# Five joints of a two-block workspace-attention kernel rewritten: first tile, A scratch, B order, block end, last two tiles

### What does this kernel compute?

```python
# stage 1: per channel, forward and backward scans along time
ek = exp(min(k, 30)); ekv = ek * v             # k = v = fside
nf, df = scan(a*decay + ekv), scan(b*decay + ek)   # nb, db: the same, reversed
euk = exp(min(u + k, 30))
x = sigmoid(r) * (nf + nb - ekv + euk*v) / max(df + db - ek + euk, 1e-8) * (0.8 + 0.2*tf)
for _ in range(2):                             # the two blocks
    logits = rms(x, norm_pre_w) @ compete_w.T + compete_b
    vals, idx = top_k(logits over time, 4)     # for each of 16 slots
    ws = rms(ws + softmax(vals) @ gathered(x @ write_w.T + write_b), norm_post_w)
    kk, vv = ws @ wk.T + bk, ws @ wv.T + bv    # 16 slots, 16 heads of 64
    att = softmax((x @ wq.T + bq) . kk / 8)
    x = rms(x + (att . vv) @ out_proj_w.T + out_proj_b, norm_post_w)
return x_input + x
```

### What does the change do?

- First tile: ScalarE exponentiates the first `ek` ahead of the small constants, GpSimd multiplies the first `ekv` ahead of capping the second k and the first r, VectorE makes `product(0)` after the first halves, and the constants that only the heads use are made in the last iteration.
- A's scratch holds each partition's two sequences side by side. The first tile's x is loaded ahead of the fourth B group's store, and the bias of sequence 1 behind all of them. VectorE's last copy to the staging buffer follows its first B group.
- End of block one: ScalarE and VectorE take the last tiles' steps in another order, the last transposed tile goes to `y`, two plain multiplications that nothing reads are added on TensorE, and one weight load moves from this tail to the second head.
- Second tail: VectorE adds the input to the last two tiles in place of GpSimd, and the last tile runs in halves, each stored by itself.

The diff, cut to its core; `logits_natural`, `residual`, `norm`, `expo`, `next_square`, `next_norm`, `logit_parts`, `logit_columns`, `columns` and `att_rows` hold the old steps under names.

```diff
-        A_d = nc.dram_tensor("A_scratch", [B, HP, P, NC * 32], fp32).ap()
+        A_d = nc.dram_tensor("A_scratch", [HP, P, B - 2, NC * 32], fp32).ap()
...
         decay2 = banks[3][:, 512:512 + NT]
+        small = banks[3][:, 512 + NT:512 + NT + 32]
+        decay_ps = banks[3][:, 512 + NT + 32:512 + 2 * NT + 32]
...
-            step(nc.vector.memset(base[0:32, 1:2], 0.25))
-            step(nc.vector.memset(base[32:64, 1:2], 2.0 * T + 0.25))
...
-            step(nc.vector.tensor_tensor(decay2, decay[:], decay[:], ALU.mult))
+            step(nc.vector.tensor_tensor(decay_ps.rearrange("p (b c) -> p b c", b=B),
+                                         wcol[:].rearrange("p (b c) -> p b c", b=B), half, ALU.mult))
+            step(nc.vector.tensor_tensor(decay2, decay[:], decay_ps, ALU.mult))
             step(nc.vector.tensor_copy(gain[:], g4))
 
-            step(nc.vector.memset(base[64:96, 1:2], 4.0 * T + 0.25))
-            step(nc.vector.memset(base[96:P, 1:2], 6.0 * T + 0.25))
+        def head_constants_dve(dve):
             dve.wait_ge(c_id, 4)
+            for q in range(B):
+                nc.vector.memset(base[32 * q:32 * q + 32, 1:2], 2.0 * T * q + 0.25).then_inc(hc_base, 1)
...
-            step(nc.vector.tensor_reduce(base[:, 0:1], quarters[:, :, S:32], AXXY, ALU.add))
-            step(nc.vector.tensor_tensor(base[:, 0:1], base[:, 0:1], base[:, 1:2], ALU.add))
+            nc.vector.tensor_reduce(base[:, 0:1], quarters[:, :, S:32], AXXY, ALU.add).then_inc(hc_base, 1)
+            dve.wait_ge(hc_base, B + 1)
+            nc.vector.tensor_tensor(base[:, 0:1], base[:, 0:1], base[:, 1:2], ALU.add).then_inc(hc_dup, 1)
             for h in range(2):
-                step(nc.vector.tensor_copy(dup[:, :, h, :], quarters[:, :, 0:S]))
+                nc.vector.tensor_copy(dup[:, :, h, :], quarters[:, :, 0:S]).then_inc(hc_dup, 1)
 
...
             nc.scalar.activation(wcol[:], wcol[:], ACT.Exp, scale=-1.0).then_inc(c_act, 1)
-            act.wait_ge(c_dve, 8)
+            act.wait_ge(kc_ok, 1)
+            nc.scalar.activation(ek[0], ek[0], ACT.Exp).then_inc(ek_ok, 1)
+            act.wait_ge(c_dve, 6)
             nc.scalar.activation(small[:, 4:8], small[:, 0:4], ACT.Exp, scale=-1.0).then_inc(c_act, 1)
...
-                        wait(act, kc_ok, i + 1)
-                        nc.scalar.activation(ek[i % 2], ek[i % 2], ACT.Exp).then_inc(ek_ok, 1)
-                        if i == 0:
-                            act.wait_ge(c_dve, 16)
+                        if i > 0:
+                            wait(act, kc_ok, i + 1)
+                            nc.scalar.activation(ek[i % 2], ek[i % 2], ACT.Exp).then_inc(ek_ok, 1)
+                        else:
+                            act.wait_ge(c_dve, 12)
...
-                product(0)
...
+                        if n == 0:
+                            product(0)
...
+                    if n == NT:
+                        head_constants_dve(dve)
...
+                cap_k(0, 0)
+                product_k(0, 0)
+                cap_k(1, 1)
+                cap_r(0, 0)
+                for i in range(1, NT + 2):
...
-                    if i < NT:
-                        wait(pool, k_in[p], (i // 2 + 1) * 16)
-                        wait(pool, prek_ok, 2 * (i - 1))
-                        wait(pool, ekv_ok, i - 1)
-                        nc.gpsimd.tensor_scalar(ek[p], kbuf[p], EXP_MAX, None, ALU.min).then_inc(kc_ok, 1)
+                    if 1 < i < NT:
+                        cap_k(i, p)
...
-                        r = rbuf[i % 3]
-                        wait(pool, er_raw, i + 1)
-                        nc.gpsimd.tensor_scalar(r, r, ER_CAP, None, ALU.min).then_inc(er_ok, 1)
-                        wait(pool, ek_ok, i + 1)
-                        wait(pool, prev_ok, 2 * i)
-                        nc.gpsimd.tensor_tensor(ekv, ek[p], kbuf[p], ALU.mult).then_inc(ekv_ok, 1)
+                        cap_r(i, p)
+                        product_k(i, p)
...
+                    else:
+                        sp.wait_ge(x1T_out, 16 * NT)
+                        first_piece(sp, 1, 2)
...
-                        sp.dma_start(A_d[2:B, i, :, :].rearrange("b p x -> p b x"),
-                                     stageA[i % NA].rearrange("p (b x) -> p b x", b=2)).then_inc(st_a[i % NA], 16)
+                        sp.dma_start(A_d[i, :, :, :].rearrange("p b x -> p (b x)"), stageA[i % NA])\
+                            .then_inc(st_a[i % NA], 16)
                     sp.wait_ge(st_s, 32)
                     load_bias(sp, t, 0)
+                    sp.wait_ge(x0_out if t == 0 else x1T_out, 16 * NT)
                     for g, (k, b) in enumerate(groups):
+                        if g == 3:
+                            sp.wait_ge(grp_ps, 4)
+                            for m in range(2):
+                                load_x(sp, t, 0, m, m, m)
                         if b >= 2:
                             wait_group(sp, g)
                             sp.dma_start(Bm_d[b, k, :, :], stageB[k, b]).then_inc(b_out[t][k, b], 16)
-                        if g == 3:
-                            load_bias(sp, t, 1)
-                            sp.wait_ge(grp_ps, 4)
-                            sp.wait_ge(x0_out if t == 0 else x1T_out, 16 * NT)
-                            for m in range(2):
-                                load_x(sp, t, 0, m, m, m)
+                    load_bias(sp, t, 1)
...
+                def copy_stage(eng, copy, i):
+
+                    done, ps = ev_d if i % 2 else ev_a, prod(i)
+                    new = ps[:, :].rearrange("p (c b r) -> p b c r", c=NC, b=B)
                     wait(eng, st_a[i % NA], 16 * (i // NA))
                     copy(stageA[i % NA].rearrange("p (b c r) -> p b c r", b=2, c=NC), new[:, 2:B, :, :])\
                         .then_inc(done, 1)
@@ -807,7 +838,8 @@
...
-                        copy_product(dve, nc.vector.tensor_copy, i)
+                        copy_home(dve, nc.vector.tensor_copy, i)
+                        if i < HP - 1:
+                            copy_stage(dve, nc.vector.tensor_copy, i)
...
+                        if g == 1:
+                            copy_stage(dve, nc.vector.tensor_copy, HP - 1)
...
-                            sp.dma_start(x1T_d[m, :, :], x1T).then_inc(x1T_out, 16)
+                            sp.dma_start(x1T_d[m, :, :], x1T if m < NT - 1 else y).then_inc(x1T_out, 16)
+                        elif isinstance(m, int) and m == NT - 2:
+                            sp.wait_ge(last_fin, 1)
+                            sp.dma_start(out[m, :, :], x1s[p]).then_inc(x1_out[p], 16)
+                        elif isinstance(m, int) and m == NT - 1:
+                            for h in range(2):
+                                half = slice(CH * h, CH * h + CH)
+                                sp.wait_ge(last_fin, h + 2)
+                                sp.dma_start(out[m, :, half], x1s[p][:, half]).then_inc(x1_out[p], 16)
                         else:
...
-                        first_piece(sp, 1, 2)
...
+                            if m == NT:
+                                wait(pe, bias_ok, NT)
+                                for _ in range(2):
+                                    nc.tensor.matmul(banks[0][:, 0:512], ident[:], xres[:, 0, 0:4, :],
+                                                     start=True, stop=True)
...
+                            if not first and isinstance(m, int) and m == NT - 1:
                                 for h in range(2):
                                     cols = slice(512 * h, 512 * h + 512)
-                                    last = nc.tensor.matmul(ps_o[:, cols], attT[:, k * P:(k + 1) * P],
-                                                            Bmat[k][:, i, cols], start=(k == 0), stop=(k == 1),
-                                                            skip_group_check=True)
-                            last.then_inc(o_ps, 1)
+                                    for k in range(2):
+                                        last = nc.tensor.matmul(ps_o[:, cols], attT[:, k * P:(k + 1) * P],
+                                                                Bmat[k][:, i, cols], start=(k == 0), stop=(k == 1),
+                                                                skip_group_check=True)
+                                    last.then_inc(last_o, 1)
+                            else:
+                                for k in range(2):
+                                    for h in range(2):
+                                        cols = slice(512 * h, 512 * h + 512)
+                                        last = nc.tensor.matmul(ps_o[:, cols], attT[:, k * P:(k + 1) * P],
+                                                                Bmat[k][:, i, cols], start=(k == 0), stop=(k == 1),
+                                                                skip_group_check=True)
+                                last.then_inc(o_ps, 1)
...
```

(195 more changed lines are left out.)

46 lines of the change are left out of this document (4 added, 42 removed).

### What does the profiler show before the change?

How to read it: one execution, slowest core, us unless ns; L and a number is a source line. 1 busy time by engine, 2 the same in 40 slices (tenths; PEclk the granted TensorE clock), 3 DMA queues, 4 the chain that set the end, 5 groups by cost and what they waited for, 6 DMA issues and landing times. The chain is left out here.

```text
span 1071.5 us, 14810 instructions
## 1 busy us (share of the span) xinstructions
PE 1007.6 (94%) x4972; PEld 571.2 (53%) x4972; DVE 724.6 (68%) x1004; ACT 574.9 (54%) x960; POOL 458.7 (43%) x214
## 2 busy tenths in 40 slices
PE   1999999999999989899999999998898999999995
PEld 0444444444444435466666666665353666666663
DVE  5999999999999732345555555554332566766664
ACT  3888888888898611235555555556112233233332
POOL 7899999999999410001111111111100133323333
PEclk9999999999999999999999999999899999999999
DMA  4456565666656689844466575645698566868664
GB/s 142 158 175 217 162 217 172 212 181 188 205 174 200 209 282 375 300 148 177 176 230 210 185 239 188 237 173 210 227 371 302 186 210 239 285 232 296 219 217 157
DMA packets 129886, 232.55 MB, mean 217 GB/s; under 512 B 8705, under 2 KB 83585, under 8 KB 129825
## 3 DMA queue, kind: packets, MB, share of 16 engines
q1 hardware_dynamic: 126880, 221.27, 61.1%
q10 hardware_dynamic: 2304, 8.39, 1.9%
q0 software_dynamic: 640, 2.10, 0.7%
HBM read 139.45 MB, written 92.28 MB: 216 GB/s over the span
## 5 line engine op out<-in xcount | busy, mean ns | idle before, releaser
L1045 PE MATMUL bank<-work 128*128 128x256 f32 (+1 forms) x992 | 237.0, 382 | 0.9 <-PEq L598 0.9
L1074 PE MATMUL bank<-work 128*128 128x512 f32 (+1 forms) x512 | 230.3, 592 | 2.1 <-ACT work L1174 1.3
L1045 PEld LDWEIGHTS bank<-work 128*128 128x128 f32 x992 | 181.3, 190 | 35.7 <-issue 16.5
L1224 POOL COPY xres<-work 128x1024 f32<-128x1024 f32 x32 | 33.4, 1043 | 326.6 <-DVE work L1156 326.6
L1234 POOL TENSOR_TENSOR work<-work 128x1024 f32<-128x1024 f32 x32 | 75.5, 2360 | 227.6 <-DVE work L1156 222.9
L453 PE MATMUL bank<-work,ident 128*128 128x512 f32 x256 | 126.9, 619 | 24.1 <-DVE work L368 22.7
L1074 PEld LDWEIGHTS bank<-work 128*128 128x128 f32 x512 | 97.1, 190 | 97.6 <-issue 91.8
L1107 DVE TENSOR_TENSOR work<-bank,sbias 128x256 f32<-128x256 f32 x64 | 27.2, 425 | 167.5 <-PE bank L1045 142.9
L438 POOL TENSOR_TENSOR work<-work 128x1024 f32<-128x1024 f32 x32 | 85.2, 2663 | 22.6 <-DVE work L360 8.2
L432 POOL TENSOR_SCALAR work<-work 128x1024 f32<-128x1024 f32 x32 | 89.1, 2785 | 4.0 <-DMA work<-in_kT 1.4
L453 PEld LDWEIGHTS bank<-work,ident 128*128 128x128 f32 x256 | 44.1, 191 | 87.2 <-issue 59.5
(11 more groups left out here) (161 smaller groups left out, 1569.3 us busy)
## 6 DMA issues: line engine op xcount, KB each, us to landing
work<-in_kT SPq DMA_DIRECT2D x32, 512.0 KB, 3.6
work<-in_xT SPq DMA_DIRECT2D x32, 512.0 KB, 3.9
x0T_scratch<-work SPq DMA_DIRECT2D x32, 512.0 KB, 3.3
x_natural_scratch<-xres SPq DMA_DIRECT2D x32, 512.0 KB, 5.1
work<-x0T_scratch SPq DMA_DIRECT2D x32, 512.0 KB, 4.6
x_natural_scratch<-work SPq DMA_DIRECT2D x32, 512.0 KB, 3.3
x1T_scratch<-work SPq DMA_DIRECT2D x32, 512.0 KB, 2.8
work<-x1T_scratch SPq DMA_DIRECT2D x32, 512.0 KB, 5.0
```

Of the source, the lines that this page charges most:

```text
L1045: last = nc.tensor.matmul(ps_s[p], xTb[p][:, c, :], Amat[:, i, :, c * 32:c * 32 + 32], start=(c == 0), stop=(c == NC - 1))
L1074: last = nc.tensor.matmul(ps_o[:, cols], attT[:, k * P:(k + 1) * P], Bmat[k][:, i, cols], start=(k == 0), stop=(k == 1), skip_group_check= ...
```

### What were the times without the change?

| what | value |
|---|---|
| median of three runs | 1074.88 us (1074.87 to 1079.17) |
| the profiled execution, and its span | 1073.17 us, 1071.5 us |
| PE busy | 1007.6 us (94%) |
| DVE busy | 724.6 us (68%) |
| ACT busy | 574.9 us (54%) |
| POOL busy | 458.7 us (43%) |
| DMA | 129886 packets, 232.55 MB, mean 217 GB/s |

### What was predicted before the run?

The prediction took VectorE and GpSimd, almost never idle, to bound stage 1, and waits the ends of the heads; 3.5 + 3 + 6 + 3 = 15.5 us, a little off for contention, gave 1060.5 us, range 1056 to 1067 us.

### Faster or slower?

Faster: a run takes 1.6% less time than it did.

The changed kernel takes 1058.97 us (median of four runs, 1057.75 to 1061.63); the kernel before took 1076.12 us beside it. The ratio is 0.9838 (95% interval 0.9814 to 0.9863), some 17 us less. The profiled execution took 1058.57 us with a span of 1056.7 us, 14.8 us shorter than before.

The account below looks back on a forecast made before the run.

Parts of the forecast that it names:

- Stage 1: Start of the kernel: the first `ekv` almost 5 us earlier reaches the stage's end, GpSimd gaining less than VectorE; 3.5 us.
- End of block one: Last tile of block one: residual ahead of the logits step returns about 1.9 us, shorter ScalarE way perhaps one more; 3 us.
- Ends of the heads: End of each of two heads: longer pieces in A's scratch and earlier x load shorten VectorE's and TensorE's waits; 3 us each.
- Last two tiles: Last tile, residual to end of last addition: halves and addition fused on VectorE make 6.7 us about 3.7 us; 3 us.
- The slower end: Second head: moved weight load lands late, stalls projections; stage 1 falls back, transfers take heads' gain; 1081 us, chance 0.03 slower.

### Why the prediction held as a sum and failed in some steps

The main cause of the measured 17 us is the end of the two heads, and in it the place of the first tile's x loads. With those loads (and the one bias load that moved with them) put back behind the fourth B group's store the kernel took 1069.66 us in place of 1058.97 us, and TensorE waited up to 3.50 us for x. From the first B group on TensorE to the first scores 19.77 and 19.29 us then passed, as in the kernel before (19.82 and 19.74 us), in place of 15.40 and 15.28 us. What was left of the gain, some 6.5 us, is about what stage 1 (3.0 us) and the last two tiles (3.2 us) gave in that run. In the profiled executions of the change the ends of the two heads became 3.65 and 3.78 us shorter, stage 1 4.30 us, the last two tiles 3.23 us. No run put stage 1 or the last two tiles back alone: for these two the cause is read from the timelines.

- **Stage 1, forecast 3.5 us, measured 4.30 us in the profiles.** The forecast said that an earlier first `ekv` would carry to the end of the stage, because VectorE and GpSimd are almost never idle there, and that GpSimd would limit the gain. The first half holds: before, VectorE was busy for 322.7 us of the 325 us from 25 to 350 us, and 3.8 us were won at the first scan and 4.3 us at the row index. The second does not: GpSimd's second product came only 1.8 us sooner (20.85 us, before 22.65 us), but VectorE's second tile was already 4.1 us ahead. The six further runs all kept stage 1 and reached that index at 379.5 to 380.4 us, so 2.6 to 4.3 us is what the traces bear out.
- **End of block one, forecast 3 us, measured none.** This is the step that failed. The chain of ScalarE, VectorE and TensorE did become shorter, by 2.9 us. The forecast took its end for the start of the next head. It isn't: all engines enter the next block together, and SyncE came last, with a weight load that waited for the last natural store, issued at 738.98 us, to land. Before, SyncE's last load had gone out at 755.27 us, 0.4 us ahead of the last logits copy, so a shorter chain alone could win little. In the change the last natural store went out 1.4 us sooner behind the last bias addition (16.0 us, before 17.4 us), but took 8.75 us to land, before 6.88 us. With the whole joint put back the kernel took 1059.63 us, and that store again 6.91 us. With SyncE's waiting load moved out of the block the head began 4.0 us sooner, but the gathers waited for another store, and the time was 1058.36 us. The stores landed among dense transfers: from 735 to 748 us their share was 1.00 at 380 GB/s, with 420 GB/s in the five microseconds from 740. The Trainium skill, page "DMA: Bandwidth & Descriptors", section "Where 436 GB/s comes from", gives 435 GB/s as the ceiling of the SBUF ports that DMA goes through, and about 358 GB/s for a core from the HBM side, which it says binds for transfers between HBM and SBUF. The 420 GB/s of that stretch lie just below the first figure and above the second, and the measurement decides.
- **Ends of the heads, forecast 3 us each, measured 3.65 and 3.78 us.** The size was nearly right, the reasons only in part. The forecast named VectorE's wait of 3.17 us for a store of A and TensorE's wait of 1.82 us for x, and gave both the longer pieces and the earlier load a share. In the second head VectorE's wait hardly moved (2.70 us). The wait for x went altogether, a wait of 2.07 us for a bank shrank to 0.29 and 0.38 us, and the last four groups ran at a granted clock of 1.00 in place of 0.81, 7.41 us in place of 8.77 us, which the forecast hadn't counted. About 0.8 us was given back at the second tail's start, where SyncE issued its last B store at 820.67 us and TensorE then waited 1.26 us for the change of block, before 0.47 us. Single executions differ here: in a later run whose edit left the first head as in the change, its end took 37.98 us, before 38.09 us, with a wait of 4.75 us for a store of A. What the layout gives by itself stays open: with it put back the kernel took 1062.0 us, and the intervals overlap.
- **Last two tiles, forecast 3 us, measured 3.23 us.** Here too the size was right and the reason only in part. From the last residual to the end of the last addition the forecast wanted 3.7 us in place of 6.7 us, and 4.8 us were measured, a gain of 1.9 us. The rest it hadn't counted: the residual starts 0.9 us sooner, on the first half of its product, and the end behind the last addition is about 0.4 us shorter. All six further runs, which kept this part, took 15.0 to 15.4 us from the last bias addition to the end, before 18.59 us.

So the forecast of 1060.5 us came near 1058.97 us partly by luck, with one term of 3 us that paid nothing and others that paid a little more. The slower end that it named, a stall of the second head's projections by the moved load, didn't come: from the first maximum to `vvz` the second head took 38.80 us, before 38.92 us.

### What carries over to other kernels?

Where all engines change blocks together, the block ends with its slowest queue: read SyncE's last issue, and what it waits for, before a shorter chain on the compute engines is counted. A load that the next stage begins with should not stand in its queue behind a store that waits for something else; here putting it back there took away the whole gain of the two heads. An edit undone in the changed kernel isn't the edit done in the old one: with the x loads and the staging copy put back and the new layout kept, the ends of the heads took 40.50 and 41.90 us, longer than before (38.09 and 39.25 us).

### What did the runs show of the hardware?

A wait can cost more than it lasts. With the x loads and the staging copy put back in their old places, TensorE waited 3.71 us for x, and its 16 score products took 6.48 us in place of 3.72 us. The granted clock was 1.00 in the products ahead of the wait, 0.84 in the wait, and 0.52 (about 1.2 GHz) in the first 5.9 us behind it. The Trainium skill, page "TensorE: Matmul & The Clock Gate", section "HAM oscillation — how this bites in real kernels", describes a kernel in which the products behind each wait for a transfer begin at the lower clock. This trace agrees for that wait. In the second head of the run with only the x loads put back, a wait of 3.50 us was followed by score products of 3.69 us at a granted clock of 1.00, so it did not follow every time. Nor did a shorter wait always spare the clock: in that run's first head the products behind a wait of 2.04 us ran at 0.81.

A 512 KB store of a transposed tile landed after 2.8 us in the median of the whole execution. In the run with the last waiting weight load moved out of the block the last one landed after 7.7 us, with the transfers' share at 0.88 meanwhile, and with four of these loads held back after 5.4 us, at a share of 0.56.
